# Graph attention on one core: probability-value product in six blocks per pair of query tiles, another unit order and queue order

### What does this kernel compute?

```python
q = (x @ Wq.T + bq).reshape(b, n, H, DK).transpose(0, 2, 1, 3)   # k, v alike
logits = jnp.einsum('bhqd,bhkd->bhqk', q, k) / np.sqrt(DK)
logits = logits + jnp.log(jnp.clip(adj, ADJ_MIN, None))[:, None, :, :]
attn = jax.nn.softmax(logits, axis=-1)
out = jnp.einsum('bhqk,bhkd->bhqd', attn, v)
out = out.transpose(0, 2, 1, 3).reshape(b, n, d) @ Wo.T + bo
return _layer_norm(x + out, gamma, beta)
```

### What was edited?

The 16 matmul groups of a pair are issued in six blocks in place of eight: quad 1 at steps 3, 4, 5, 6 (3, 1, 2, 2 groups) where it was 2, 3, 4, 5, 7 (1, 1, 3, 1, 2); quad 0 at steps 13 and 15 (4 and 4 groups) where it was 12, 14, 15 (3, 3, 2). The sequence of units changes; heads 4 and 5 still stand at steps 1, 3, 6 and 8. ScalarE takes the next pair's logarithm at step 11 in place of 13, and VectorE normalises quad 0 at the start of step 0 in place of step 1. In the DMA queue some entries change places; the amounts moved stay.

```diff
-LOG_NEXT_STEP = 13
+LOG_NEXT_STEP = 11
...
-ORDER = ((0, 0), (4, 0), (3, 0), (5, 0), (2, 0), (1, 0), (5, 1), (0, 1),
-         (4, 1), (3, 1), (1, 1), (2, 1), (7, 0), (7, 1), (6, 1), (6, 0))
+ORDER = ((0, 0), (5, 0), (3, 0), (4, 0), (1, 0), (2, 0), (5, 1), (0, 1),
+         (4, 1), (1, 1), (3, 1), (2, 1), (6, 1), (7, 0), (7, 1), (6, 0))
...
-PV_PREV = {2: (0,), 3: (1,), 4: (2, 3, 4), 5: (5,), 7: (6, 7)}
-PV_CUR = {12: (0, 1, 2), 14: (3, 4, 5), 15: (6, 7)}
+PV_PREV = {3: (0, 1, 2), 4: (3,), 5: (4, 5), 6: (6, 7)}
+PV_CUR = {13: (0, 1, 2, 3), 15: (4, 5, 6, 7)}
 INV_STEPS = (14, 6)
-NORM_STEPS = (1, 8)
+NORM_STEPS = (0, 8)
...
+                if projecting:
+                    store_projection(g, b, i, 0)
                 if projecting and i == 0:
...
                     load_x(x_raw, b + 2, 0)
-                if projecting:
-                    store_projection(g, b, i, 0)
...
+                if last_of_batch and has_next:
+
+                    sp.wait_ge(scores_ready, UNITS * g + 10)
+                    load_k(0, b + 1)
                 if i == 0 and has_prev:
                     wait_stored(b, (0, 0))
 
+                    sp.wait_ge(pv_done, QUADS * g)
+                    load_v(1, b)
+                if i == 0 and has_prev:
+
                     sp.wait_ge(pv_done, QUADS * g - 1)
                     load_v(0, b)
-                if last_of_batch and has_next:
-
-                    sp.wait_ge(scores_ready, UNITS * g + 11)
-                    load_k(0, b + 1)
-                if i == 0 and has_prev:
-
-                    sp.wait_ge(pv_done, QUADS * g)
-                    load_v(1, b)
...
                 regroup(g, 0)
+                if last_of_batch and has_next:
+
+                    sp.wait_ge(scores_ready, UNITS * g + 12)
+                    load_k(1, b + 1)
                 if projecting:
                     store_projection(g, b, i, 1)
-                if last_of_batch and has_next:
-
-                    sp.wait_ge(scores_ready, UNITS * g + 12)
-                    load_k(1, b + 1)
...
                     store_projection(g, b, i, 2)
-                if 2 * g + 4 < QT * PAIRS:
-
-                    sp.wait_ge(logits_ready, UNITS * g + 15)
-                    load_adj(2 * g + 4)
```

More of the change, by code:

```diff
@@ L373, in _ @@
             sp.wait_ge(proj_done, 5)
-            place_keys(4)
+            place_keys(5)
             store_first(5, 0, PAIR, first_stored[1])
@@ L380, in _ @@
             load_q_early(0, 1)
-            place_keys(5)
+            place_keys(4)
+            place_keys(1)
             place_keys(2)
-            place_keys(1)
             load_q_late(0)
+            place_keys(6)
             place_keys(7)
-            place_keys(6)
             store_first(2, PAIR, TOK, queries_stored)
@@ L455, in attend @@
                 regroup(g, 0)
-                if projecting:
-                    store_projection(g, b, i, 1)
                 if last_of_batch and has_next:
@@ L461, in attend @@
                     load_k(1, b + 1)
+                if projecting:
+                    store_projection(g, b, i, 1)
                 regroup(g, 1)
@@ L483, in attend @@
                              .rearrange("(s p) d -> p s d", p=P)).then_inc(x_loaded, 16)
+                if 2 * g + 4 < QT * PAIRS:
+                    sp.wait_ge(logits_ready, UNITS * g + 15)
+                    load_adj(2 * g + 4)
                 if last_of_batch and has_next:
```

### Where does the old version spend its time?

One profiled execution on the slowest core, in us unless ns is written; L12 is line 12 of the kernel. 1 busy time (PEld: TensorE's weight loads), 2 busy tenths in 40 slices (PEclk: granted clock), 3 DMA queues, 4 the chain that ended last, 5 costly groups with the idle time before them and its releaser, 6 DMA issues. The chain is left out here.

```text
span 1124.1 us, 25089 instructions
## 1 busy us (share of the span) xinstructions
PE 1092.4 (97%) x9344; PEld 791.5 (70%) x9344; DVE 1010.4 (90%) x1773; ACT 1016.1 (90%) x1812; POOL 457.5 (41%) x368
## 2 busy tenths in 40 slices
PE   6699999999999999999999999999999999999997
PEld 5467777777777677777677777777777777766664
DVE  4789999999999999999999999999999999989995
ACT  3799999999999999999999999999999999989994
POOL 2023254452444523355432444534255442344433
PEclk9899999999999999999999999999999999999999
DMA  8996699777996689876898668987689777975444
GB/s 252 270 311 198 198 313 289 241 244 231 277 312 222 197 272 317 267 232 195 274 341 261 205 216 290 300 291 207 197 308 281 255 215 222 293 223 157 141 122 104
DMA packets 156999, 273.77 MB, mean 244 GB/s; under 512 B 16080, under 2 KB 90320, under 8 KB 156880
## 3 DMA queue, kind: packets, MB, share of 16 engines
q1 hardware_dynamic: 156880, 272.17, 77.6%
HBM read 122.16 MB, written 78.64 MB: 179 GB/s over the span
## 5 line engine op out<-in xcount | busy, mean ns | idle before, releaser
L875 DVE CUSTOM_DVE_ANT_0 neg_logits<-score,adj_log 128x1024 f32<-128x1024 f32 x512 | 616.6, 1210 | 51.1 <-PE score L577 49.6
L756 ACT ACTIVATE neg_logits<-neg_logits,neg_max 128x1024 f32<-128x1024 f32 x512 | 592.7, 1158 | 46.7 <-DVE neg_max L875 41.7
L606 PEld LDWEIGHTS ring<-ident,neg_logits 128*128 128x128 f32 x3072 | 357.8, 141 | 133.4 <-issue 74.3
L606 PE MATMUL ring<-ident,neg_logits 128*128 128x128 f32 x3072 | 450.1, 276 | 1.0 <-ACT probs_T L810 0.9
L810 ACT COPY probs_T<-ring 128x512 f32<-128x512 f32 x576 | 319.1, 584 | 28.7 <-PE ring L606 27.2
L1007 POOL TENSOR_SCALAR adj_log<-adj_log 128x1024 f32<-128x1024 f32 x64 | 177.8, 2778 | 310.3 <-DMA adj_log<-adj 310.3
L577 PE MATMUL score<-k_stack,q_early 128*128 128x512 f32 x768 | 270.1, 434 | 12.1 <-DMA q_early<-q_parts 5.4
L635 PE MATMUL attn<-probs_T,v_sb 128*32 128x256 f32 x4096 | 273.5, 385 | 0.1
L635 PEld LDWEIGHTS attn<-probs_T,v_sb 128*32 128x32 f32 x4096 | 107.5, 109 | 93.0 <-issue 48.7
L890 DVE STREAM_TRANSPOSE turned_probs<-neg_logits 128x1024 f32<-128x1024 f32 x128 | 158.5, 1238 | 2.5 <-DMA probs_T<-turned_probs 2.5
L958 DVE COPY probs_T<-ring 128x512 f32<-128x512 f32 x192 | 130.9, 682 | 27.6 <-PE ring L606 27.5
(11 more groups left out here) (63 smaller groups left out, 854.9 us busy)
## 6 DMA issues: line engine op xcount, KB each, us to landing
probs_T<-turned_probs SPq DMA_DIRECT2D x512, 128.0 KB, 3.8
adj_log<-adj SPq DMA_DIRECT2D x64, 512.0 KB, 5.8
k_parts<-proj_out SPq DMA_DIRECT2D x56, 512.0 KB, 5.6
q_parts<-proj_out SPq DMA_DIRECT2D x56, 512.0 KB, 5.7
k_stack<-k_parts SPq DMA_DIRECT2D x28, 1024.0 KB, 7.2
q_early<-q_parts SPq DMA_DIRECT2D x32, 512.0 KB, 5.6
x_raw<-xT SPq DMA_DIRECT2D x16, 512.0 KB, 6.7
q_early<-q_parts SPq DMA_DIRECT2D x32, 256.0 KB, 3.3
```

Source lines behind the costliest of these rows:

```text
L606: mm = nc.tensor.transpose(bank[:, k * P:(k + 1) * P], neg_logits[j % LSLOTS][:, kt * P:(kt + 1) * P], ident[:])
L756: nc.scalar.activation(neg_logits[j % LSLOTS][:], neg_logits[j % LSLOTS][:], ACT.Exp, bias=neg_max[j % LSLOTS][:], scale=-1.0, accum_out=r ...
L875: nc.vector.tensor_tensor_reduce(neg_logits[j % LSLOTS][:], score[j % 2][:], adj_log[(QT * g + t) % ADJ_SLOTS][:], -1.0, NEVER, ALU.add, A ...
```

### What were the times without the change?

| quantity | value |
| --- | --- |
| median of 3 runs | 1124.75 us (1123.18 to 1125.19) |
| profiled execution | 1125.92 us, span 1124.1 us |
| TensorE matmul busy | 1092.4 us (97%) |
| VectorE busy | 1010.4 us (90%) |
| ScalarE busy | 1016.1 us (90%) |
| GpSimd busy | 457.5 us (41%) |
| mean granted TensorE clock | 0.994 of full speed |
| mean DMA rate | 244 GB/s |

### What did the forecast say?

TensorE was taken to bound the kernel, its matmuls busy 97% of the span. Two borders fewer per pair save at most 18 us, about half expected (9 us), giving 1115.5 us, between 1106 and 1126.

### Faster or slower?

Run time went up by 1.9%.

The changed kernel takes 1146.41 us (median of 4 runs, 1145.54 to 1147.98) against 1124.03 us (4 runs): ratio 1.0194, 95% interval 1.0181 to 1.0207. It is slower by some 22 us.

The account below looks back on a forecast made before the run.

Parts of the forecast that it names:

- The price of a block: On TensorE, from distances between score starts: a block costs 0.28 us whatever its size, plus 0.43 us per 8 matmuls.
- The discount to half: Of at most 18 us saved, about 9 us expected: step 14's inverse transposes break alone; VectorE and ScalarE are close behind.
- The sum: On TensorE, two blocks fewer save at most 0.56 us per pair, 18 us over 32 pairs; about 9 us expected.
- The block in step 6: Counted in favour, unsized: VectorE turns a unit there, TensorE has little else; quad 1's earlier end gives its normalisation slack.
- The earlier logarithm: ScalarE's logarithm, moved from step 13 to 11, should lie off the path; no size given.
- The way to the other side that was named: Steps 13 and 15 last 3.35 us, VectorE runs dry; 0.6 us per pair gives about 1135 us; slower overall 0.16.
- Unit order and queue order: The DMA queue's new order should lie off the path; no size, and unit order not forecast separately.

### Why was the prediction wrong?

**The main cause.** The change made the kernel slower by 1.9% because of where two blocks of the probability-value product now stand (a block is the run of its matmuls between two runs of a step's transposes). The block at step 12 covered the emptying of a PSUM bank that TensorE needs next; it went to step 13. The block at step 7 stood behind that step's score; it went into step 6, ahead of the score, and VectorE came late with what TensorE needs at step 8. Moving only these two blocks, to steps 12 and 7, turned 1146.4 us into 1118.8 us, 0.5% faster than the kernel before. Each alone gave back about half: the block at 12 left 1131.5 us, the one at 7 1133.5 us. By the step lengths the new waits of TensorE are (1.43 + 0.38) us x 14 pairs of each kind at step 12 = 25 us, and 0.47 us x 31 at step 8 = 15 us, 40 us together; the saved borders are about 0.59 us x 31 = 18 us; the difference, an estimate of 22 us, is what was measured (1146.4 against 1124.0 us).

**The price of a block: right.** It was read from the trace of the kernel before as 0.28 us for standing there (its border) and 0.43 us a group. A block of four groups then makes a step of 3.35 us, and 3.35 to 3.36 us is what these steps last. Two borders fewer were to be worth 0.56 us a pair; outside of the new waits a pair is 0.59 us shorter. The discount to half, for the inverse's transposes that now stand alone and for the engines close behind, was not what went wrong: step 14, with these transposes alone in its break, lasts 1.56 us, 0.22 us more than a bare step, and they cost 3.14 - 1.34 - 0.28 - 3 x 0.43 = 0.23 us beside the block before.

**The step that failed: moved blocks counted by their own time alone.** The sum took two borders off TensorE, put the move of the other blocks at nothing, and did not ask what the other engines do under a block or wait for behind it. At step 12 it was this. The projection of step 11 fills one of three PSUM banks in turn; ScalarE (0.68 us) and VectorE (0.75 us) must empty it before the second half of step 12's transposes. In the kernel before 24 matmul instructions into another bank, 1.44 us from their start to that of the next transposes, stood between; now the transposes sit idle for 1.21 us behind VectorE's part. The Trainium skill's page "Perfetto Trace Analysis", section "Matmuls", asks that independent matmul groups rotate through PSUM banks so that the emptying of one overlaps the matmuls of the next; the trace agrees, and shows that three banks are not enough here when only two runs of four transposes and a score stand between: these begin at 474.39 us, the last of them at 475.29 us, and the bank is empty at 477.04 us. A wait that doesn't stand in the list of waits of the kernel before may be absent only because something covers it.

**The block in step 6: counted in favour, and wrong.** The prediction held that it costs little there, as TensorE has little else to do in that step, and that the earlier end of quad 1 gives its normalisation slack. But TensorE's short step 6 was what brought VectorE its next score early. With the block in it that score begins 1.84 us after step 6 in place of 0.69 us, VectorE runs dry for 0.52 us, and the normalisation, which stands behind the logits of that score in VectorE's program whenever the product ended, begins 0.48 us later. TensorE reaches step 8 no earlier than before (3.18 against 3.19 us after step 6) and waits 13.9 us in all. With this block alone put back at step 7 TensorE's wait is 0.6 us, VectorE's waits for scores fall from 41.8 to 27.7 us, and the kernel takes 1133.5 us.

**The earlier logarithm: forecast off the path, wrong where step 12 is bare.** ScalarE has the 1.07 us of the logarithm at step 11 ahead of the emptying of the projection, and that moved by 0.71 us. With the logarithm alone put back at step 13 the kernel took 1136.3 us, 10 us less than the changed kernel. With the eight old blocks the same early logarithm cost nothing: 1122.9 us, ratio 0.9986 (0.9973 to 0.9999), as the block at step 12 covers it. So it is an accomplice: 10 us hang on both together. The Trainium skill's page "TensorE: Matmul & The Clock Gate", section "Architectural detail", says that ScalarE and VectorE take their queues strictly in order; the trace agrees at both waits: ScalarE begins to empty the bank at 475.58 us behind logarithm (473.49 us) and exponential, and VectorE normalises at 433.05 us behind the logits (431.90 us).

**The way to the other side that was named: not in the place named.** The prediction feared that steps 13 and 15, at 3.35 us each, let VectorE run dry on its two score banks. Behind step 15 VectorE does wait for a score, 0.71 us a pair, but it waited 1.14 us there before; behind step 13 it doesn't. With both blocks moved, two still four groups long, its waits for scores are 26.7 us against 49.6 us, in a kernel faster than before. Where running dry did cost time was step 7, behind a block of two groups.

**Unit order and queue order: off the path, as forecast.** With the old blocks, the new orders, the earlier logarithm and the earlier normalisation of quad 0 together give 0.9986 of the time of before; none of them was put back alone but the logarithm.

### What carries over to other kernels?

Before work is moved on an engine that bounds, list for each place what the other engines do in its shadow: which bank is being emptied, which operand is being made, and how long after the move its consumer arrives. List as well what the work will stand in front of: a slack place can be what lets another engine start early. Price a moved block as its border plus the waits that it uncovers or causes, by adding the durations of the chain (here 0.68 + 0.75 us and the queue ahead of them). Here a small change on an engine with slack, the logarithm, cost nothing while a cover stood and cost the bounding engine 10 us once it was gone.

### What did the runs show that was not expected?

A saving on TensorE didn't count where VectorE was just behind: with quad 0's block at step 12 the two short steps 13 and 14 ran up against VectorE, and steps 14 and 15 took 0.33 us a pair more than with the block at 13 (1.82 and 3.43 against 1.56 and 3.36 us). By these lengths the kernel with both blocks moved would have been faster still without that, by an estimated 10 us over 31 pairs; a place of the blocks that has both was not tried.

TensorE's busy time fell from 1092.4 to 1081.2 us with the same matmuls in it, while the kernel got slower: with modelled ends and overlapping records it isn't the engine's work, and the distances between starts, 1.34 to 3.36 us a step, told where time went.
